# Last phase of a four-layer graph network on one core: fewer node blocks beside the relation stage, a second place for normalised rows, a second PSUM bank for messages

## The chip, the cores and the metric

The program runs on one core of a Trainium2 chip. The metric is the device time of one execution in microseconds (us). Before the change the median of three runs is 3071.49 us (3066.27 to 3076.2). The profile shows one execution, which took 3071.59 us; its span, from the first instruction to the last, is 3069.9 us.

## The reference, cut to what matters

There are 50,000 nodes with 128 float32 features and 12,500 edges with a source node, a destination node and one of four relations. Four layers follow each other, each of the form "x = x + layer(relu(layernorm(x)))". The third and the fourth layer, which the last phase of the kernel computes, are:

```python
# layer 2 (relations): m is the source's message, gamma and beta come from the destination
hW = einsum('nd,rdo->rno', h, W_rel);  hF = einsum('nd,rdo->rno', h, film_rel)
m = hW[etypes, src]; fw = hF[etypes, dst]
m = relu(fw[:, :128] * m + fw[:, 128:])
x = x + segment_sum(m, dst) + h_bias + h @ loop_w
# layer 3: sum of the sources' rows, and the node's own row
x = x + segment_sum(h[src], dst) @ W_neigh.T + b_neigh + h @ W_self.T + b_self
```

A node that is nobody's destination needs neither sum, only the two products with loop_w and W_self. The kernel therefore computes those two products for all nodes, and computes the rows of edge sources and destinations apart; the destinations' final rows are scattered over the node results at the end.

## The kernel before, in words

The kernel has three phases, and the change touches only the last (`third_phase`, from about 1878 us of the span on). It has two strands of work.

The first is the **edge strand**, a sequence of stages, in blocks of 512 rows (448 for destinations) of 4 tiles:
- `f` (`Film`, lines 1778 to 1986), the relation stage: 25 blocks. POOL gathers the sources' rows by indirect DMA, SP loads the destinations' rows. For each of the two (k = 0 sources, k = 1 destinations) it takes the layer norm (DVE statistics, ACT square root at line 224 and normalisation at line 246), transposes on PE (`turn`, line 1950), copies the transpose out of PSUM on ACT (`lift`, line 1917), multiplies on DVE with a mask for each of four relations (`mask`, line 1884) and multiplies on PE with the relations' weights (line 1971 for sources, line 1981 for destinations) and with loop_w (`update`, line 1961).
- `totals4`, a check for long runs of equal destinations, in one step.
- `d2`, the first side stage: 28 blocks, in which PE sums messages of equal destinations (`multiply`, line 618) into PSUM bank `p_u`, and DVE adds the node's row (`finish`, line 498).
- `s3`, the source stage: 25 blocks. Load, gather, layer norm, transpose (line 603), `lift` (571), a product with W_neigh into PSUM bank `p_m` (`compose`, line 629), copy out on ACT (`send`, line 577), store.
- `totals5`, and `d3`, the last side stage: 28 blocks, ending in a scatter by indirect DMA on POOL (line 448).

The second is the **node strand**, `n` (`LastNodes`, from line 1989): 98 blocks of 512 nodes. For each layer k = 0, 1: statistics, normalisation into the buffer `hn[k]` (ACT `apply`, line 246, four instructions), transposes on PE (`turn`, line 2087, four) into the one PSUM bank `n_t`, copy out on ACT (`lift`, line 2067), a product on PE (`multiply`, a bias matmul at line 2096 and eight at 2098, into `n_y0` or `n_y1`), and the sum with x on DVE (line 2048). `DN = 1` means one buffer `hn[k]` for each layer.

The order of instructions on each engine is written out by a planner. Each stage has a number of **places** (blocks times stride, plus its longest lag): `f` 25 x 2 + 14 = 64, `d2` 32, `s3` 35, `n` 98 + 16 = 114. `weave` walks over the plan; at a stage's place p each step of lag l handles block (p - l) / stride. `woven` (line 2182) puts the node places among the edge places: a stage gets node places in proportion to its number of places times a figure in `each` (line 2355), and all 114 are used up by the end of `totals5`. With the sum 64 x 7 + 8 + 32 x 3 + 35 x 5 + 8 = 735, `f` gets 69 node places (1.09 beside each of its own), `totals4` 1, `d2` 15 (0.47), `s3` 27 (0.78) and `totals5` 2. Every engine, SP's queue of DMA issues too, goes through the plan in this order and waits where a semaphore is not yet there.

At a node place ACT issues lift(1), apply(0), lift(0), apply(1), for different blocks (lags 13, 5, 6, 11), and PE issues turn(0), multiply(0), multiply(1), turn(1) (lags 6, 7, 14, 12). The waits among them: `turn` waits for the `lift` that emptied the bank `n_t` last; `lift` waits for its `turn`; and `apply(k, b)` waits until the block that held the buffer has been transposed:

```python
            if b >= self.DN:
                act.wait_ge(self.turned[k], b - self.DN + 1)
```

With DN = 1 that is block b - 1, whose `turn` stands at the same place on PE.

In `s3`, `compose(b)` waits for `send(b - 1)`, since there is one bank `p_m`. `Film`'s and `s3`'s buffers share one SBUF tensor, `arena`, of 41 blocks of columns.

Of the kernel before, what the change touches and what calls it, by code (L numbers as in the profile page):

```python
# [10 lines left out]
ACT = mybir.ActivationFunctionType  # L11

P = 128
TPB = 4
BLK = P * TPB
# [24 lines left out]
class Bench:  # L40


    def __init__(self, nc, name):
        self.nc, self.name, self.ctx, self.used = nc, name, ExitStack(), []
# [62 lines left out]
def flat(ap):  # L107
    return ap.rearrange("p t d -> p (t d)")


def tiles(ap, width=P):
    return ap.rearrange("p (t d) -> p t d", d=width)
# [169 lines left out]
class RowStage(Stage):  # L282
# [3 lines left out]
    def __init__(self, w, c, e, name, rows, count, *, before=None, source=None, fetch=None, mend=None, keep=None,  # L286
                 norm=True, extra=None, sums=None, update=None, bias=None, relu=False, out=None,
                 message=None, message_scale=None, message_bias=None, message_out=None, total=None, normed_out=None, scatter=None,
                 scatter_after=None, power=False):
        self.w, self.c, self.e, self.rows, self.count, self.nc = w, c, e, rows, count, w.nc  # L290
        self.before, self.source, self.fetch, self.mend, self.keep, self.norm, self.extra = (
            before, source, fetch, mend, keep, norm, extra)
        self.sums, self.update, self.bias, self.relu, self.out = sums, update, bias, relu, out
        self.message, self.message_scale, self.message_bias, self.message_out = message, message_scale, message_bias, message_out
        self.total, self.normed_out, self.scatter, self.scatter_after, self.power = total, normed_out, scatter, scatter_after, power
        self.updates = update is not None or sums is not None
        if source is not None:
            self.loaded = e.landing("loaded", e.DX, count)
        if fetch is not None or mend is not None:
            self.brought = e.landing("brought", e.DX, count, TPB)  # L300
        if extra is not None:
            self.extra_loaded = e.landing("extra", e.DR, count)
        if sums is not None:
            self.window_loaded = e.landing("window", e.DW, count)
        if keep is not None:
            self.kept = e.landing("kept", e.DX, count)
        if self.updates:
            self.stored = e.landing("stored" if scatter is None else "scattered", e.DY, count, 1 if scatter is None else TPB)
            self.y_ready = e.tally("y", count)
        if message is not None:  # L310
            self.msg_stored = e.landing("sent", e.DY, count)
            self.msg_ready, self.messaged = e.tally("msg", count), e.tally("messaged", count)
        if self.updates:
            self.multiplied = e.tally("mult", count)
        self.last_use = self.messaged if message is not None else self.multiplied
        self.turns = update is not None or message is not None
        if self.turns:
            self.turned, self.hT_ready = e.tally("turned", count), e.tally("hT", count)
        if norm:
            self.ln, self.norm_ready = Moments(w, e.ln, f"{name}_ln", count, rows=rows, tally=e.tally), e.tally("norm", count)  # L320
        if total is not None:
            self.ln2 = Moments(w, e.ln, f"{name}_ln2", count, rows=rows, tally=e.tally)
            self.normed, self.summed = e.tally("normed", count), e.tally("summed", count)
            self.normed_stored = e.landing("normed_stored", e.DH, count)
        self.wide_send = message_bias is not None or message_scale is not None
        self.bring_lag = 1 if mend is not None else 0
        self.first = self.bring_lag + 2
        self.turn_lag = self.first + 3 if norm else self.first
        self.mult_lag = self.turn_lag + 2 if self.turns else self.first
        self.last_lag = self.mult_lag + (4 if total is not None else 2)  # L330
# [18 lines left out]

    def cols(self, t):  # L350
        return slice(t * self.rows, (t + 1) * self.rows)

    def finished(self, eng):

# [107 lines left out]
    def vector(self, dve):  # L462
        nc, e, c = self.nc, self.e, self.c
# [37 lines left out]
        def send(b):  # L501
            self.messaged.wait(dve, b + 1)
            if b >= e.DY:
                self.msg_stored.wait(dve, b - e.DY)
            if self.message_bias is not None:
                by, op = over_tiles(self.message_bias, self.rows), ALU.add
            else:
                by, op = self.message_scale[0:self.rows, b * TPB:(b + 1) * TPB].unsqueeze(2).to_broadcast([self.rows, TPB, P]), ALU.mult
            nc.vector.tensor_tensor(self.msg(b), tiles(e.p_m[0:self.rows, :]), by, op).then_inc(self.msg_ready.sem, 1)

        def statistics2(b):
            self.y_ready.wait(dve, b + 1)
# [17 lines left out]
        f, m = self.first, self.mult_lag  # L530
# [14 lines left out]
    def scalar(self, act):  # L545
        nc, e = self.nc, self.e

        def apply(b):
            self.input_ready(act, b)
            if b >= e.DH:  # L550
                self.turned.wait(act, b - e.DH + 1)
            self.ln.apply(act, self.hn(b), self.x(b), b).then_inc(self.norm_ready.sem, 1)

        def deviation(b):
            self.ln.deviation(act, b)

        def deviation2(b):
            self.ln2.deviation(act, b)

        def apply2(b):  # L560
            self.y_ready.wait(act, b + 1)
            if b >= e.DH:
                self.summed.wait(act, b - e.DH + 1)
                self.normed_stored.wait(act, b - e.DH)
            self.ln2.apply(act, e.hn[0:self.rows, b % e.DH], self.y(b), b).then_inc(self.normed.sem, 1)

        def lift(b):
            self.turned.wait(act, b + 1)
            if b >= e.DH:
                self.last_use.wait(act, b - e.DH + 1)  # L570
            nc.scalar.activation(self.hT(b), e.p_t[:, 0:self.rows * TPB], ACT.Copy).then_inc(self.hT_ready.sem, 1)  # L571

        def send(b):
            self.messaged.wait(act, b + 1)
            if b >= e.DY:
                self.msg_stored.wait(act, b - e.DY)
            nc.scalar.activation(flat(self.msg(b)), e.p_m[0:self.rows, :], ACT.Copy).then_inc(self.msg_ready.sem, 1)

        steps = []
        if self.turns:  # L580
            steps.append((self.turn_lag + 1, lift))
        if self.message is not None and not self.wide_send:
            steps.append((self.mult_lag + 1, send))
        if self.norm:
            steps.append((self.first + 2, apply))
            if not self.power:
                steps.append((self.first, deviation))
        if self.total is not None:
            steps += [(self.mult_lag + 3, apply2), (self.mult_lag + 1, deviation2)]
        return steps  # L590

    def tensor(self, pe):
        nc, e, c = self.nc, self.e, self.c
# [29 lines left out]

        def compose(b):
            self.hT_ready.wait(pe, b + 1)
            if b >= 1:
                self.msg_ready.wait(pe, b)
            for t in range(TPB):
                last = nc.tensor.matmul(e.p_m[0:self.rows, t * P:(t + 1) * P], self.hT(b)[:, self.cols(t)], self.message,  # L629
                                        start=True, stop=True)  # L630
            last.then_inc(self.messaged.sem, 1)

# [122 lines left out]
class FirstNodes(Stage):  # L755


    DX, DY, DH, D2, G = 13, 5, 2, 4, 2
# [1019 lines left out]
class Film(Stage):  # L1778
# [3 lines left out]
    DX, DD, DR, DN, DH, DY = 7, 6, 3, 2, 2, 2  # L1782
# [206 lines left out]
class LastNodes(Stage):  # L1989


    DX, D3, DY, DN, DH = 9, 7, 3, 1, 2

    def __init__(self, w, c, count, source, out, tail, banks):
        self.w, self.c, self.nc, self.count, self.source, self.out, self.tail = w, c, w.nc, count, source, out, tail
# [336 lines left out]
def third_phase(nc, c, args, dram, out):  # L2332
    with Bench(nc, "c") as w:
# [1 line left out]
        c.weights_in(w, names)  # L2335
        p_f = w.ps("p_f", (P, 2 * BLK))
        p_t, p_u, p_m, n_t, n_y0, n_y1 = (w.ps(n) for n in ("p_t", "p_u", "p_m", "n_t", "n_y0", "n_y1"))
        arena = w.sb("arena", [P, 41 * BLK])
        film_room = Room(arena[:, :])
        regs, sums = {}, Totals.semaphores(w)  # L2340
        E, D, N = c.tiles // TPB, c.side_tiles // TPB, c.node_blocks
# [4 lines left out]
        e = EdgeBuffers(w, Room(arena[:, :]), p_t, p_u, p_m)  # L2346
# [5 lines left out]
        st["n"] = LastNodes(w, c, N, dram.n_x2, out, c.tail, (n_t, n_y0, n_y1))  # L2352
        st["d3"] = RowStage(w, c, e, "d3", SIDE, D, before=st["s3"], source=dram.d_x3, extra=dram.d_x3, sums=c.msg,
                            update=W["W_self"], bias=B["b_last"], scatter=out, scatter_after=st["n"].finished)
        each = {"weights": 0, "f": 7, "totals4": 8, "d2": 3, "s3": 5, "totals5": 8, "d3": 5}
        edge = [(name, len(places(name, st[name])), each[name], None) for name in ("weights", "f", "totals4", "d2", "s3", "totals5", "d3")]
        plan = woven(edge, len(places("n", st["n"])), "n", "totals5")
        run_phase(w.block(), plan, st)
# [89 lines left out]
```

## Time and profile before

| | |
|---|---|
| median of 3 runs | 3071.49 us |
| the profiled execution | 3071.59 us, span 3069.9 us |
| PE busy | 2386.7 us, 78% of the span |
| DVE busy | 2189.0 us, 71% |
| ACT busy | 1760.8 us, 57% |
| POOL busy | 1234.2 us, 40% |
| mean granted TensorE clock | 0.914 of 2.4 GHz |

The busy figures are means over the whole span. The stretches of the last phase that the change is about can be told by their PE lines: the relation stage's matmuls run from about 1936 to 2548 us, the first side stage's from 2592 to 2676, the source stage's products from 2736 to 2897, and the last side stage follows until the end. Between them lie the stretches in which one stage drains and the next fills. The chain that ended last, at the very end, is POOL's scatter at line 448. An idle time marked "issue" is one for which the profile shows no releaser.

### The profile page before, as it was taken

The page shows a single profiled execution, that of the slowest core. Times are in us where ns is not written, and L with a number is a line of the kernel's source. Part 1 is how long each engine was busy: PE and PEld are TensorE (multiplying, and loading weights), DVE is VectorE, ACT ScalarE, POOL GpSimd, SP SyncE. Part 2 cuts the span into 40 slices and gives each one's busy share as a digit, 9 for nine tenths or more (in the row PEclk, how much of TensorE's full clock was granted, in tenths as well). Part 3 has the DMA queues.
Part 4 walks back from the last instruction along what each step waited for, and adds up shares of the span by engine and source line. Part 5 has one row for each costly group of instructions (what it writes and reads, how often), then busy time and mean ns, then how long its engine had stood idle before and what let it go on. Part 6 is the DMA issues. An engine that isn't in the chain of part 4 may idle for free. (4 is left out here: it accounts for less than half of the span.)

```text
span 3069.9 us, 51910 instructions
## 1 busy us (share of the span) xinstructions
PE 2386.7 (78%) x14795; PEld 1929.8 (63%) x14940; DVE 2189.0 (71%) x8469; ACT 1760.8 (57%) x4428; POOL 1234.2 (40%) x1193
## 2 busy tenths in 40 slices
PE   4678827777779678999999993798988897866573
PEld 0256616666678555667776662687878786755563
DVE  7889937776446369988888996777777765765451
ACT  0269926676336367665555663565565556677641
POOL 5767777501730188321111224643333000065076
PEclk9989968989999799999999996899999999988887
DMA  2477728987889845544444443343343335943482
GB/s 75 120 221 216 223 61 239 282 232 215 232 220 285 223 142 170 168 148 137 137 137 130 150 138 118 98 122 109 98 126 100 105 93 147 293 120 112 126 214 79
DMA packets 626104, 488.23 MB, mean 159 GB/s; under 512 B 51242, under 2 KB 514597, under 8 KB 625812
## 3 DMA queue, kind: packets, MB, share of 16 engines
q1 hardware_dynamic: 593044, 453.29, 50.2%
q0 software_dynamic: 32768, 31.53, 4.5%
q8 instruction: 124, 2.03, 0.3%
q14 instruction: 168, 1.38, 0.1%
HBM read 291.59 MB, written 213.95 MB: 165 GB/s over the span
## 5 line engine op out<-in xcount | busy, mean ns | idle before, releaser
L246 ACT ACTIVATE c_n_hn<-c_n_x,c_n_ln_shift,c_n_ln_rstd 128x128 f32<-128x128 f32 x784 | 322.7, 482 | 252.3 <-issue 245.2
L234 POOL TENSOR_TENSOR b_g_ln_rstd<-b_g_ln_var,minus_half 128x4 f32<-128x4 f32 x126 | 154.8, 1229 | 490.4 <-DVE b_g_ln_var L218 490.4
L437 POOL DMA_INDIRECT c_arena<-d_x,at_src x100 | 99.6, 996 | 373.5 <-DMA c_arena<-s_x 347.7
L2087 PE MATMUL c_n_t<-ident,c_n_hn 128*128 128x128 f32 x784 | 133.5, 298 | 149.4 <-ACT c_n_hT L2067 108.1
L1884 DVE SCALAR_TENSOR_TENSOR c_arena<-c_arena 128x512 f32<-128x512 int32 x200 | 124.9, 686 | 145.4 <-ACT c_arena L1917 145.4
L1759 PE MATMUL b_p_y<-b_center,b_g_eT 128*128 128x128 f32 x1008 | 198.9, 279 | 5.8 <-DVE b_g_eT L1597 5.8
L1700 ACT ACTIVATE b_g_zn<-b_p_y,b_g_ln_rstd 128x128 f32<-128x128 f32 x504 | 143.7, 371 | 102.1 <-POOL b_g_ln_rstd L234 102.0
L2087 PEld LDWEIGHTS c_n_t<-ident,c_n_hn 128*128 128x128 f32 x784 | 95.7, 152 | 168.9 <-issue 158.2
L1760 PE MATMUL b_p_y<-b_center,b_g_nT 128*128 128x128 f32 x1008 | 195.8, 276 | 0.0
L437 POOL DMA_INDIRECT b_e_x<-d_x,at_src x100 | 111.8, 1118 | 200.0 <-DMA b_e_x<-s_x 172.5
L1854 POOL DMA_INDIRECT c_arena<-n_x,src_row x100 | 106.5, 1065 | 212.5 <-DVE c_arena L1892 175.0
L1981 PE MATMUL c_p_f<-c_w_w_film,c_arena 128*128 128x256 f32 x800 | 176.8, 379 | 0.0
L437 POOL DMA_INDIRECT a_e_x<-d_h,at_src x100 | 99.6, 996 | 188.4 <-DMA a_e_x<-s_h 160.1
L1759 PEld LDWEIGHTS b_p_y<-b_center,b_g_eT 128*128 128x128 f32 x1008 | 152.8, 190 | 31.9 <-DVE b_g_eT L1597 28.3
L194 DVE BATCH_NORM_STATS2 c_n_ln_stats<-c_n_x 128x6 f32<-128x128 f32 x784 | 160.8, 277 | 11.7 <-DMA c_n_x<-n_x 11.5
L1681 ACT ACTIVATE b_g_zT<-b_p_z,g_all 128x512 f32<-128x512 f32 x126 | 85.1, 676 | 143.8 <-PE b_p_z L1743 75.8
L246 ACT ACTIVATE a_n_hn<-a_n_x,a_n_ln_shift,a_n_ln_rstd 128x128 f32<-128x128 f32 x392 | 160.4, 483 | 7.6 <-DVE a_n_ln_shift L240 7.6
L1981 PEld LDWEIGHTS c_p_f<-c_w_w_film,c_arena 128*128 128x128 f32 x800 | 150.1, 190 | 19.4
L246 ACT ACTIVATE a_n_h<-a_n_y,a_n_ln_shift,a_n_ln_rstd 128x128 f32<-128x128 f32 x392 | 160.3, 482 | 0.0
L1760 PEld LDWEIGHTS b_p_y<-b_center,b_g_nT 128*128 128x128 f32 x1008 | 152.5, 190 | 0.0
L621 PE MATMUL a_e_p_y<-a_w_W,a_e_hT 128*112 128x128 f32 (+1 forms) x848 | 147.1, 287 | 2.6 <-DVE a_e_y L496 1.3
L448 POOL DMA_INDIRECT out<-c_arena,write_at x112 | 105.5, 942 | 98.7 <-DVE c_arena L498 66.7
(280 smaller groups left out, 7514.2 us busy)
## 6 DMA issues: line engine op xcount, KB each, us to landing
n_x<-a_n_y SPq DMA_DIRECT2D x98, 256.0 KB, 4.1
n_h<-a_n_h SPq DMA_DIRECT2D x98, 256.0 KB, 3.8
b_g_h<-n_h SPq DMA_DIRECT2D x98, 256.0 KB, 3.0
b_g_x<-n_x SPq DMA_DIRECT2D x98, 256.0 KB, 3.6
n_x<-b_g_y SPq DMA_DIRECT2D x98, 256.0 KB, 2.0
c_n_x<-n_x SPq DMA_DIRECT2D x98, 256.0 KB, 3.1
a_n_x<-in_x SPq DMA_DIRECT2D x97, 256.0 KB, 4.1
out<-c_n_y SPq DMA_DIRECT2D x97, 256.0 KB, 3.3
```

Of the source, the lines that this page charges most:

```text
L194: last = self.nc.vector.bn_stats(self.m.stats[0:self.rows, b % self.depth, t], x[:, t])
L234: self.nc.gpsimd.tensor_tensor(self.part(self.m.rstd, b)[:, 0], self.part(self.m.var, b)[:, 0], minus_half[0:self.rows, :], ALU.pow).then_ ...
L246: last = self.nc.scalar.activation(out[:, t], x[:, t], ACT.Relu, bias=self.column(self.m.shift, b, t), scale=self.column(self.m.rstd, b, t))
L437: nc.gpsimd.indirect_dma_start(out=self.x(b)[:, t], out_offset=None, in_=table, in_offset=bass.IndirectOffsetOnAxis(ap=column(b * TPB + t) ...
L621: last = nc.tensor.matmul(to, self.hT(b)[:, self.cols(t)], self.update, start=False, stop=t == TPB - 1)
L1700: last = nc.scalar.activation(self.zn[0:n, i % self.GD, t], self.p_y[i % 2][0:n, t * P:(t + 1) * P], ACT.Copy, scale=self.ln.m.rstd[0:n, i ...
L1759: nc.tensor.matmul(to, self.eT[:, i % self.ED, part], c.center[:, :], start=True, stop=False)
L1760: last = nc.tensor.matmul(to, self.nT[:, i % self.ND, part], c.center[:, :], start=False, stop=True)
L1854: nc.gpsimd.indirect_dma_start(out=self.xs[:, b % self.DX, t], out_offset=None, in_=self.table, in_offset=bass.IndirectOffsetOnAxis(ap=c.s ...
L1884: last = nc.vector.scalar_tensor_tensor(self.hm[k][:, q], self.rel[:, b % self.DR], float(q), self.hT[k][:, b % self.DH], ALU.is_equal, AL ...
L1981: last = nc.tensor.matmul(self.p_f[:, t * 2 * P:(t + 1) * 2 * P], self.hm[1][:, q, t * P:(t + 1) * P], c.weights["w_film"][:, q * 2 * P:(q ...
L2087: last = nc.tensor.transpose(self.p_t[:, t * P:(t + 1) * P], self.hn[k][:, b % self.DN, t], c.ident[:, :])
```

## The change

Three edits, all in the last phase. `each["f"]` goes from 7 to 4. The sum becomes 543, and the node places are divided anew: `f` 53 (0.84 beside each of its own places), `totals4` 2, `d2` 20 (0.63), `s3` 37 (1.05), `totals5` 2. `DN` goes from 1 to 2, so `apply(k, b)` waits for the transpose of block b - 2; the two blocks of columns that this takes come out of `arena`, which goes from 41 to 39. And where a stage only sends messages and has a bank `p_y` (that is `s3` alone; its `p_y` is `p_u`), its products go to `p_m` and `p_u` in turn, and `compose(b)` waits for `send(b - 2)`.

```diff
+        self.banks = 1 if self.updates or e.p_y is None else 2
...
+    def p_m(self, b):
+
+        return (self.e.p_m, self.e.p_y)[b % self.banks]
...
-            nc.scalar.activation(flat(self.msg(b)), e.p_m[0:self.rows, :], ACT.Copy).then_inc(self.msg_ready.sem, 1)
+            nc.scalar.activation(flat(self.msg(b)), self.p_m(b)[0:self.rows, :], ACT.Copy).then_inc(self.msg_ready.sem, 1)
...
-            if b >= 1:
-                self.msg_ready.wait(pe, b)
+            if b >= self.banks:
+                self.msg_ready.wait(pe, b - self.banks + 1)
             for t in range(TPB):
-                last = nc.tensor.matmul(e.p_m[0:self.rows, t * P:(t + 1) * P], self.hT(b)[:, self.cols(t)], self.message,
+                last = nc.tensor.matmul(self.p_m(b)[0:self.rows, t * P:(t + 1) * P], self.hT(b)[:, self.cols(t)], self.message,
                                         start=True, stop=True)
...
-    DX, D3, DY, DN, DH = 9, 7, 3, 1, 2
+    DX, D3, DY, DN, DH = 9, 7, 3, 2, 2
...
-        arena = w.sb("arena", [P, 41 * BLK])
+        arena = w.sb("arena", [P, 39 * BLK])
...
-        each = {"weights": 0, "f": 7, "totals4": 8, "d2": 3, "s3": 5, "totals5": 8, "d3": 5}
+        each = {"weights": 0, "f": 4, "totals4": 8, "d2": 3, "s3": 5, "totals5": 8, "d3": 5}
```

## Rows read from the trace of the kernel before

**Rows 1.** Busy time of each engine in six stretches of the last phase
```profile
core 0: us, PE busy (x) PEld busy (x) DVE busy (x) ACT busy (x) POOL busy (x), PEclk, DMA share, GB/s
1936.00:2548.00 612.00, 540.37 (x3552) 497.16 (x3606) 445.40 (x1712) 363.31 (x915) 174.31 (x167) 0.94 0.37 107
2548.00:2592.00 44.00, 28.18 (x186) 25.50 (x188) 23.39 (x105) 28.75 (x72) 0.00 (x0) 0.88 0.48 129
2592.00:2676.00 84.00, 71.28 (x546) 63.34 (x554) 62.53 (x243) 55.92 (x143) 0.00 (x0) 1.00 1.03 290
2676.00:2736.00 60.00, 35.49 (x202) 32.23 (x205) 38.59 (x204) 39.57 (x105) 36.44 (x37) 0.80 0.44 129
2736.00:2897.00 161.00, 106.64 (x697) 96.19 (x705) 76.65 (x401) 121.22 (x309) 63.15 (x64) 0.88 0.36 109
2897.00:3069.90 172.90, 90.69 (x592) 80.23 (x590) 63.44 (x337) 61.01 (x168) 105.46 (x112) 0.79 0.63 155
```
**Rows 2.** Node `apply` groups on ACT in 1936:2548, 2592:2676, 2736:2897: busy, mean | idle before
```profile
L246 ACT ACTIVATE c_n_hn<-c_n_x,c_n_ln_shift,c_n_ln_rstd 128x128 f32<-128x128 f32 x432 | 177.9, 482 | 149.8 <-issue 144.8 <-PE c_n_t L2087 5.0
...
L246 ACT ACTIVATE c_n_hn<-c_n_x,c_n_ln_shift,c_n_ln_rstd 128x128 f32<-128x128 f32 x104 | 42.8, 482 | 28.5 <-issue 28.5
...
L246 ACT ACTIVATE c_n_hn<-c_n_x,c_n_ln_shift,c_n_ln_rstd 128x128 f32<-128x128 f32 x112 | 46.1, 482 | 35.0 <-issue 32.9 <-PE c_n_t L2087 2.1
```
**Rows 3.** Timeline of ACT in the relation stage: start, us, instruction, [idle before]
```profile
2200.58 0.20 ACT L224 ACTIVATE c_f_ln_root<-c_f_ln_var 128x4 f32<-128x4 f32 x1 [1.63 <-DVE c_f_ln_var L218]
2200.69 0.58 ACT L2067 ACTIVATE c_n_hT<-c_n_t 128x512 f32<-128x512 f32 x1
2202.78 1.65 ACT L246 ACTIVATE c_n_hn<-c_n_x,c_n_ln_shift,c_n_ln_rstd 128x128 f32<-128x128 f32 x4 [1.50 <-issue]
...
2205.72 1.65 ACT L246 ACTIVATE c_n_hn<-c_n_x,c_n_ln_shift,c_n_ln_rstd 128x128 f32<-128x128 f32 x4 [0.82 <-issue]
2207.27 0.57 ACT L1917 ACTIVATE c_arena<-c_p_t 128x512 f32<-128x512 f32 x1
...
2211.93 0.20 ACT L224 ACTIVATE c_f_ln_root<-c_f_ln_var 128x4 f32<-128x4 f32 x1 [2.55 <-DVE c_f_ln_var L218]
```
**Rows 4.** Timeline of PE over the same block
```profile
2200.76 1.05 PE L1961 MATMUL c_p_u<-c_w_loop_w,c_arena 128*128 128x128 f32 x8
...
2202.09 0.60 PE L2087 MATMUL c_n_t<-ident,c_n_hn 128*128 128x128 f32 x4
...
2205.00 0.63 PE L2087 MATMUL c_n_t<-ident,c_n_hn 128*128 128x128 f32 x4
2205.47 3.74 PE L1971 MATMUL c_p_m<-c_w_w_rel,c_arena 128*128 128x128 f32 x32
...
2212.77 1.09 PE L2087 MATMUL c_n_t<-ident,c_n_hn 128*128 128x128 f32 x4 [2.02 <-ACT c_n_hT L2067]
...
2217.55 7.07 PE L1981 MATMUL c_p_f<-c_w_w_film,c_arena 128*128 128x256 f32 x32
2224.67 1.05 PE L1961 MATMUL c_p_u<-c_w_loop_w,c_arena 128*128 128x128 f32 x8
```
**Rows 5.** DVE's masks: one in the timeline, and their group over 1936:2548
```profile
2207.88 2.50 DVE L1884 SCALAR_TENSOR_TENSOR c_arena<-c_arena 128x512 f32<-128x512 int32 x4 [2.07 <-ACT c_arena L1917]
...
L1884 DVE SCALAR_TENSOR_TENSOR c_arena<-c_arena 128x512 f32<-128x512 int32 x195 | 121.8, 686 | 144.4 <-ACT c_arena L1917 144.4
```
**Rows 6.** Groups of PE over 1936:2548: destinations' products and node transposes
```profile
L1981 PE MATMUL c_p_f<-c_w_w_film,c_arena 128*128 128x256 f32 x800 | 176.8, 379 | 0.0
...
L2087 PE MATMUL c_n_t<-ident,c_n_hn 128*128 128x128 f32 x428 | 71.3, 293 | 61.3 <-ACT c_n_hT L2067 57.8 <-issue 1.2
```
**Rows 7.** Group of the first side stage's sums on PE, 2592:2676
```profile
L618 PE MATMUL c_p_u<-c_arena,same 128*112 128x128 f32 x224 | 30.9, 281 | 11.8 <-DVE c_arena L498 11.8
```
**Rows 8.** Source stage, 2736:2897: groups of `compose` on PE and `send` on ACT
```profile
L629 PE MATMUL c_p_m<-c_w_W_neigh,c_arena 128*128 128x128 f32 x200 | 34.8, 330 | 0.1
...
L577 ACT ACTIVATE c_arena<-c_p_m 128x512 f32<-128x512 f32 x25 | 14.6, 582 | 2.8 <-PE c_p_m L629 2.7
```

More of the change, by code:

```diff
@@ L508, in send @@
                 by, op = self.message_scale[0:self.rows, b * TPB:(b + 1) * TPB].unsqueeze(2).to_broadcast([self.rows, TPB, P]), ALU.mult
-            nc.vector.tensor_tensor(self.msg(b), tiles(e.p_m[0:self.rows, :]), by, op).then_inc(self.msg_ready.sem, 1)
+            nc.vector.tensor_tensor(self.msg(b), tiles(self.p_m(b)[0:self.rows, :]), by, op).then_inc(self.msg_ready.sem, 1)
         def statistics2(b):
```

## The prediction

> **What bounds the kernel now.** I read the busy time by stretch first, then, in each stretch, what ACT and PE waited for, then the timeline of one block. The relation stage is the largest stretch: 612 us [rows 1], 25 blocks (800 matmuls at line 1981, 32 a block), with 107 node transposes of four, that is 53.5 node blocks [rows 6]. PE is busy for 540 of the 612 us at a granted clock of 0.94 [rows 1], which looks like a bound, but the timeline shows a ring that runs through ACT. At a node place ACT copies a transpose out (2200.69 to 2201.27), then stands for 1.50 us and starts to normalise at 2202.78, 0.09 us after PE's transposes (2202.09 + 0.60 = 2202.69) [rows 3, 4]. The second normalisation starts at 2205.72, again 0.09 us after transposes (2205.00 + 0.63) [rows 3, 4]. That is `apply` waiting for the one `hn` buffer. Only then can ACT do the relation stage's `lift` (2207.27), which DVE's masks wait for (2.50 us of them from 2207.88) [rows 3, 5]; ACT's square root waits 2.55 us for DVE's statistics behind those masks, and only after it (2211.93) comes the next node's `lift` [rows 3], for which PE has stood idle 2.02 us [rows 4]. Over the stretch: ACT idle 149.8 us before 108 normalisations, 1.39 us each [rows 2]; DVE idle 144.4 us before masks [rows 5]; PE idle 61.3 us before node transposes [rows 6].
>
> In the first side stage ACT's busy time and its idle time before `apply` make up the whole: 55.9 + 28.5 = 84.4 of 84 us [rows 1, 2]. In the source stage 121.2 + 35.0 + 2.8 (before `send`) = 159 of 161 us [rows 1, 2, 8]. So both run at ACT's pace, a quarter to a third of it this wait.
>
> **The change part by part.** All sums are against the profiled execution, 3071.6 us, which is the median of the runs (3071.5) to 0.1 us.
>
> *The relation stage (second buffer and fewer nodes).* With two buffers `apply(b)` asks for the transpose of b - 2, which PE did a place earlier, so both waits go. What is late next is PE itself. The block from 2200.76 to 2224.67 lasts 23.91 us with two nodes [rows 4]: the relation work is 1.33 us (to 2202.09), 5.28 (from 2205.47 until the idle 2.02 us before 2212.77) and 7.12 (from 2217.55), sum 13.73; a node is 3.38 (2202.09 to 2205.47), the other one 4.78 because it began at half speed, and 2.02 is idle. For the stretch before that gives 25 x 13.73 + 53.5 x 3.38 = 524 us of PE work; the other 88 of the 612 us are idle time and slow clock. After, the nodes inside it are 50 places x 0.84 = 42, and the work 343 + 142 = 485 us. Below that the stretch can't go. The ring is now shorter than PE: a place took 612 / 50 = 12.24 us with 1.07 nodes; a node is about 4.2 us on ACT (two copies of about 0.55 and two normalisations of 1.55, as from 2205.72 to 2207.27 [rows 3]) and 2.8 us of waits (149.8 / 53.5), so the rest is 12.24 - 1.07 x 7.0 = 4.75, and without waits and with 0.84 nodes a place needs 8.3 us, against PE's 485 / 50 = 9.7. Some unevenness stays, since places of PE take about 8 and 12 us in turn; I keep two fifths of the 88 us, 35, because PE's idle time before node transposes was 61 of them and most of it answers to the ring. That makes 520 us: **-92**. Bounds: 485 (-127), or all of the 88 us kept, 573 (-39).
>
> The clock is part of that. After the 2.02 us gap the same four transposes took 1.09 us instead of 0.60, and the first side stage, where PE stands idle for only 13 of 84 us in short pieces, had a granted clock of 1.00 [rows 1, 4]. The Trainium skill, "TensorE: Matmul & The Clock Gate", section "What's actually happening", says that the low clock is the default and that activity lifts it; the trace agrees. By that rule alone the slow part, 88 - 61 = 27 us, would go whole and two fifths of the idle 61, 24, would stay: 509 us, -103 instead of -92.
>
> *Relation stage drains, side stage fills (44 us, 2548 to 2592).* Node places here: 4 of the drain x 0.84, 2 at `totals4`, 2 x 0.63, together 6.6, before 6.3. ACT paces them, before 44 / 6.3 = 7.0 us each; without the waits 4.2, and I take 4.7 since PE runs cold between short pieces: 31 us, **-13**. Floor: the messages' last store and the reload of windows have to fit in; bounds -20 and +2.
>
> *First side stage (84 us).* 0.63 instead of 0.47 nodes beside 28 places: 17.6 instead of 13.1. ACT needs 17.6 x 4.2 = 74 us, so PE is late next: 17.6 x 3.38 = 59, sums 31 [rows 7], and each side block that follows another directly waits for DVE to empty `p_u` (11.8 us for about 15 [rows 7], 0.8 each, 10 left: 8): 98, less some overlap, 96: **+12**. The data of 4.5 more nodes (0.52 MB each, in and out) at 290 GB/s, where the DMA share is already 1.03 [rows 1], is 8 us, within that. Bounds: +8, and 4.5 x 6.4 us (84 / 13.1) = +29 if the old pace stays.
>
> *Side stage drains, source stage fills (60 us).* 4 x 0.63 + 8 x 1.05 = 10.9 nodes instead of 8.1, at 5 us instead of 7.4: 54, **-6**; bounds -12 and +20.
>
> *Source stage (161 us).* At the first product the node strand stands at place 75 + 8 x 1.05 = 83.4 instead of 85 + 8 x 0.78 = 91.2. Blocks still to be normalised are 98 - 83.4 + 5 = 20 for the first layer (lag 5) and + 11 = 26 for the second, 45 or 46 against 28 before (112 instructions [rows 2]): 17 more half nodes at 2.15 us of ACT: 121 + 36 = 157 us busy. The 35 us of waits go; about 9 us of others (for the banks, for `send`) stay: 166, **+5**. Bounds: -5, and 157 + 45 x 1.25 = 213, +52, if `apply` still waits.
>
> *Two banks.* PE idles 0.1 us before `compose`, ACT 2.8 before `send` [rows 8]; at most the last blocks, with no node between, gain. **0**, bounds -3 and 0. The banks and `arena` cost no instruction. SP's and POOL's issues are the same ones at other places; POOL's gathers have slack, busy 174 of 612 us [rows 1]. The last side stage (172.9 us [rows 1]) is not touched.
>
> Sum: -92 - 13 + 12 - 6 + 5 = -94: 3071.6 - 94 = 2977.6, **2978 us**.
>
> **The rivals.** *Smaller gain: ACT, DVE and PE hand over so tightly that the relation stage keeps nearly all of its 88 us elsewhere* (masks queued behind `lift`). For it: DVE's 144 us before masks [rows 5] is a wait as long as ACT's. Against: those masks wait for ACT, which is what the buffer frees. Price: 573 us there, -39, and the rest as summed, -2: 3031; with part of the 88 us gone, 3000 to 3031, and with a source stage at +20, up to 3050.
>
> *The other side: the wait is not for the buffer.* If what ACT waits for ("issue" in the rows) is DVE's shift or something else that a second buffer leaves, a node keeps its 7.0 us, and nodes only move: relation stage 50 x (4.75 + 0.84 x 7.0) = 532, -80; drain +2, side stage +29, filling 10.9 x 7.4 = 81, +21, source stage +52. Sum +24: 3096. It decides as soon as the waits stay above about 1 us for each `apply`, since the stages that receive the 16 nodes have ACT as their bound and pay all of it. Against: the 0.09 us after PE's transposes, twice in one block [rows 3, 4].
>
> *No change.* The second buffer frees half of the waits and moving the nodes gives it back: within 9 us of 3071.
>
> **How the numbers follow.** Forecast (2935 to 3000) 0.62; smaller gain (3000 to 3050) 0.25; no change 0.05; slower 0.08. About 0.3%, 9 us, is what a measurement of this kernel can tell. Faster 0.87, same 0.05, slower 0.08. Range: the low end is the relation stage at its floor (-127), the drain near its own (-18) and the rest as summed, 3071.6 - 127 - 18 + 11 = 2938; the high end takes in most of the smaller gain, 3035. The likeliest case has both ends on the faster side.
>
> **What would show it.** ACT's idle time before node normalisations falls from 149.8 us to under 40 in the relation stage and from 28.5 and 35.0 to under 10 in the others; the stretch from the first line 1971 to the last line 1961 is about 520 us, with PE idle under 35 us before node transposes and a clock above 0.95; line 618 takes about 96 us from first to last in the first side stage; the products at line 629 about 166 us. The prediction is wrong if ACT still stands before `apply`, if the relation stage stays above 570 us, or if the source stage grows by more than 25 us.

## The result and the profile after

The changed kernel takes 2911.2 us (median of four runs, 2907.81 to 2913.9) against 3073.55 (median of the four runs of before beside them): a ratio of 0.9475, interval 0.9455 to 0.9495. The forecast was 2978, and its low end 2938: faster, as said, but by 162 us instead of 94, and so below that low end. The profiled execution of after took 2907.81 us, its span is 2906.1.

Line numbers of after stand five above those of before in this part of the code: 1971 is now 1976, 1981 is 1986, 2067 is 2072, 2087 is 2092, 618 is 623, 629 is 634 (and so on: 1884 is 1889, 1917 is 1922). First the busy time by stage, as in [rows 1], with each stretch cut at the stage's own first and last instruction (relation, drain, first side stage, filling, source, last). Two ends are a little late: the relation stretch's by 0.5 to 0.8 us in every kernel alike, and the source stretch's, here alone, by 0.8 us, so that the source stage itself (its last product ends at 2729.7) takes 149.5 us:

```profile
core 0: us, PE busy (x) PEld busy (x) DVE busy (x) ACT busy (x) POOL busy (x), PEclk, DMA share, GB/s
1928.80:2405.10 476.30, 464.98 (x3260) 431.91 (x3260) 401.37 (x1489) 300.91 (x771) 185.46 (x168) 1.00 0.42 122
2405.10:2432.70 27.60, 22.02 (x178) 20.08 (x177) 22.71 (x105) 27.08 (x72) 0.00 (x0) 1.00 0.61 170
2432.70:2525.20 92.50, 83.19 (x669) 75.79 (x668) 77.17 (x319) 74.99 (x192) 0.00 (x0) 1.00 1.03 295
2525.20:2580.20 55.00, 39.63 (x300) 35.42 (x299) 49.27 (x251) 51.39 (x139) 34.90 (x36) 0.97 0.63 181
2580.20:2730.50 150.30, 110.04 (x879) 100.42 (x878) 103.19 (x534) 147.06 (x387) 64.63 (x65) 1.00 0.47 141
2730.50:2906.10 175.60, 89.09 (x601) 78.05 (x599) 64.16 (x338) 60.91 (x168) 105.60 (x112) 0.80 0.60 153
```

The reader is to see two things. In the relation stage PE is busy for 465 of 476 us and its granted clock is 1.00, the upper of its two levels (2.4 GHz), where it was 0.94 [rows 1]. In the source stage ACT is busy for 147 of the stretch's 150 us. Each of the two now has one engine that hardly stands; before, neither had.

The groups of instructions that answer to [rows 2, 5, 6, 7] (busy, mean ns | idle before), first the relation stage, then the first side stage (139 normalisations), then the source stage (168):

```profile
L246 ACT ACTIVATE c_n_hn<-c_n_x,c_n_ln_shift,c_n_ln_rstd 128x128 f32<-128x128 f32 x324 | 132.6, 483 | 0.0
L2072 ACT ACTIVATE c_n_hT<-c_n_t 128x512 f32<-128x512 f32 x80 | 46.9, 586 | 57.0 <-PE c_n_t L2092 57.0
L1889 DVE SCALAR_TENSOR_TENSOR c_arena<-c_arena 128x512 f32<-128x512 int32 x196 | 122.5, 687 | 40.0 <-ACT c_arena L1922 40.0
L224 ACT ACTIVATE c_f_ln_root<-c_f_ln_var 128x4 f32<-128x4 f32 x44 | 9.0, 205 | 96.8 <-DVE c_f_ln_var L218 96.8
L2092 PE MATMUL c_n_t<-ident,c_n_hn 128*128 128x128 f32 x320 | 48.4, 274 | 3.9 <-ACT c_n_hT L2072 3.8
L2101 PE MATMUL c_n_y<-bias_h_bias,unit_rows 128*128 128x512 bf16 x42 | 15.9, 378 | 7.4 <-DVE c_n_x L2053 7.4
...
L246 ACT ACTIVATE c_n_hn<-c_n_x,c_n_ln_shift,c_n_ln_rstd 128x128 f32<-128x128 f32 x139 | 57.0, 483 | 0.0
L623 PE MATMUL c_p_u<-c_arena,same 128*112 128x128 f32 x224 | 30.8, 280 | 9.3 <-DVE c_arena L503 9.2
...
L246 ACT ACTIVATE c_n_hn<-c_n_x,c_n_ln_shift,c_n_ln_rstd 128x128 f32<-128x128 f32 x168 | 73.8, 604 | 0.0
L2072 ACT ACTIVATE c_n_hT<-c_n_t 128x512 f32<-128x512 f32 x45 | 31.4, 697 | 2.0 <-PE c_n_t L2092 2.0
...
L582 ACT ACTIVATE c_arena<-c_p_m 128x512 f32<-128x512 f32 x13 | 8.8, 680 | 0.3 <-PE c_p_m L634 0.3
L582 ACT ACTIVATE c_arena<-c_p_u 128x512 f32<-128x512 f32 x12 | 8.4, 696 | 0.2 <-PE c_p_u L634 0.2
```

ACT's wait before `apply` was 149.8, 28.5 and 35.0 us [rows 2]; it is 0.0 in all three. The masks' wait fell from 144.4 to 40.0 [rows 5], PE's before node transposes from 61.3 to 3.9 [rows 6]; the sums of the first side stage still wait for DVE, 9.3 us after 11.8 [rows 7]. ACT still stands in the relation stage, but now before `lift`, for PE's transposes (57.0 us): at the node places it has turned from the engine that is waited for into the one that waits. Its longest wait there, 96.8 us before the square root for DVE's statistics, was there before too, and is no shorter:

```profile
L224 ACT ACTIVATE c_f_ln_root<-c_f_ln_var 128x4 f32<-128x4 f32 x44 | 9.0, 205 | 92.9 <-DVE c_f_ln_var L218 92.9
```

It bounds nothing now, since PE stands for only 476.3 - 465.0 = 11.3 us of the stage.

One place of a node in the relation stage, ACT and then PE:

```profile
2190.56 1.64 ACT L246 ACTIVATE c_n_hn<-c_n_x,c_n_ln_shift,c_n_ln_rstd 128x128 f32<-128x128 f32 x4
2193.86 0.60 ACT L2072 ACTIVATE c_n_hT<-c_n_t 128x512 f32<-128x512 f32 x1 [1.67 <-PE c_n_t L2092]
2194.35 1.64 ACT L246 ACTIVATE c_n_hn<-c_n_x,c_n_ln_shift,c_n_ln_rstd 128x128 f32<-128x128 f32 x4
2196.08 0.58 ACT L1922 ACTIVATE c_arena<-c_p_t 128x512 f32<-128x512 f32 x1
```

```profile
2184.77 7.07 PE L1986 MATMUL c_p_f<-c_w_w_film,c_arena 128*128 128x256 f32 x32
...
2193.22 0.60 PE L2092 MATMUL c_n_t<-ident,c_n_hn 128*128 128x128 f32 x4
...
2194.98 1.05 PE L2103 MATMUL c_n_y<-c_w_W_self,c_n_hT 128*128 128x128 f32 x8
2195.87 0.60 PE L2092 MATMUL c_n_t<-ident,c_n_hn 128*128 128x128 f32 x4
2196.31 3.74 PE L1976 MATMUL c_p_m<-c_w_w_rel,c_arena 128*128 128x128 f32 x32
```

Set these beside [rows 3, 4]. ACT has ended its first normalisation 1.67 us before `lift` can begin, so the rows are there when PE asks; its second normalisation follows a copy with no bracket behind it. PE runs from block to block without a bracket, the second transposes at 2195.87 take 0.60 us, and the node costs it 2193.22 to 2196.31 = 3.09 us.

The stages of every kernel run, in us of its profiled execution, cut in the same way ("side" is the first side stage with the filling behind it; the time ahead of the relation stage is left out):

| kernel | relation | drain | side | source | last | span |
|---|---|---|---|---|---|---|
| before | 614.5 | 42.7 | 144.0 | 160.1 | 173.7 | 3069.9 |
| after | 476.3 | 27.6 | 147.5 | 149.5 | 176.4 | 2906.1 |
| e1_buffer | 524.3 | 27.9 | 126.4 | 120.9 | 174.2 | 2900.4 |
| e2_fewer | 526.8 | 47.4 | 191.3 | 212.4 | 175.5 | 3079.4 |
| e3_banks | 614.3 | 42.6 | 143.9 | 160.5 | 174.9 | 3064.8 |
| e4_one_bank | 476.0 | 27.6 | 147.3 | 150.3 | 176.1 | 2905.5 |
| e5_first_only | 521.1 | 42.2 | 187.1 | 199.1 | 175.6 | 3059.3 |
| e6_second_only | 503.8 | 34.2 | 161.9 | 167.4 | 175.6 | 2977.8 |
| e8_f3 | 457.0 | 27.8 | 158.2 | 164.3 | 178.2 | 2917.1 |
| e9_send_dve | 475.4 | 27.6 | 147.6 | 140.1 | 175.8 | 2893.8 |
| e10_send_lift_dve | 475.8 | 27.5 | 146.0 | 140.2 | 176.4 | 2893.0 |
| e11_send_f7 | 525.0 | 27.8 | 126.4 | 113.5 | 175.5 | 2895.1 |

The relation stage starts between 1926 and 1935 us without regard to what was changed (1928.6 in e3_banks, which is as slow as before), so the 6 us by which after starts it earlier are not counted as an effect of the change.

### The profile page after: what moved, and what is told of

It is laid out like the page before. It is cut to its first block and busy times, and to the rows that moved or that the text cites. A ratio compares the mean times of both kernels' runs of the same rounds, so it can differ in the third digit from the quotient of the medians.

```text
span 2906.1 us, 52054 instructions
## 1 busy us (share of the span) xinstructions
PE 2331.7 (80%) x14940; PEld 1877.0 (65%) x14940; DVE 2191.1 (75%) x8469; ACT 1749.0 (60%) x4428; POOL 1242.2 (43%) x1193
## 5 line engine op out<-in xcount | busy, mean ns | idle before, releaser
L442 POOL DMA_INDIRECT c_arena<-d_x,at_src x100 | 99.5, 995 | 306.0 <-DMA c_arena<-s_x 280.7
L2092 PE MATMUL c_n_t<-ident,c_n_hn 128*128 128x128 f32 x784 | 120.8, 277 | 91.8 <-ACT c_n_hn L246 48.3
L2072 ACT ACTIVATE c_n_hT<-c_n_t 128x512 f32<-128x512 f32 x196 | 120.0, 612 | 79.3 <-PE c_n_t L2092 79.2
L1868 POOL DMA_INDIRECT c_arena<-d_x,at_src x100 | 108.9, 1089 | 99.9 <-DMA c_arena<-n_x,src_row 77.0
```

Of the source, the lines that this page charges most:

```text
L442: nc.gpsimd.indirect_dma_start(out=self.x(b)[:, t], out_offset=None, in_=table, in_offset=bass.IndirectOffsetOnAxis(ap=column(b * TPB + t) ...
L2072: nc.scalar.activation(self.hT[k][:, b % self.DH], self.p_t[:, :], ACT.Copy).then_inc(self.hT_ready[k], 1)
L2092: last = nc.tensor.transpose(self.p_t[:, t * P:(t + 1) * P], self.hn[k][:, b % self.DN, t], c.ident[:, :])
```

## The experiments

The theory (A in the texts on record): the wait for the one `hn` buffer set the pace of every stage; with a second place each stage runs at the pace of its busiest engine, and the other two parts of the change are worth little. The rivals are in the texts.

**The second place alone.**

```
-    DX, D3, DY, DN, DH = 9, 7, 3, 1, 2
+    DX, D3, DY, DN, DH = 9, 7, 3, 2, 2
...
-        arena = w.sb("arena", [P, 41 * BLK])
+        arena = w.sb("arena", [P, 39 * BLK])
```

> The kernel before with the second buffer for normalised rows alone (node places as before, one message bank). Theory A (the buffer is the gain; moving nodes only shifts work between stages that then have a full engine): relation stage 25 x 13.8 + 53.5 x 3.09 = 510 us, source stage at ACT's busy time, about 122 us instead of 160, the two fills together some 25 us shorter; in all about 2905 to 2925 us, as good as the changed kernel. Theory B (the buffer and the moving of nodes are each worth about half): about 2990 us.

Measured: 2904.1 us, ratio 0.9472 (0.9456 to 0.9488), the ratio of after within the intervals. Its windows over relation and source stage, and the groups of the relation stage:

```profile
core 0: us, PE busy (x) PEld busy (x) DVE busy (x) ACT busy (x) POOL busy (x), PEclk, DMA share, GB/s
1926.70:2451.00 524.30, 506.28 (x3569) 472.78 (x3623) 448.07 (x1715) 358.31 (x923) 187.49 (x169) 1.00 0.42 125
2605.30:2726.20 120.90, 88.87 (x689) 80.15 (x698) 79.23 (x416) 116.86 (x307) 72.76 (x73) 1.00 0.48 144
```

```profile
L246 ACT ACTIVATE c_n_hn<-c_n_x,c_n_ln_shift,c_n_ln_rstd 128x128 f32<-128x128 f32 x436 | 178.4, 483 | 0.0
L2087 PE MATMUL c_n_t<-ident,c_n_hn 128*128 128x128 f32 x432 | 65.3, 274 | 7.3 <-ACT c_n_hT L2067 7.2
```

With the same 432 node transposes (54 nodes) in the relation stage as before, the wait before `apply` is 0.0 here too, the transposes take 274 ns instead of 293 [rows 6], and the stage is 90 us shorter. The one edit gives the whole gain. (Of the texts' figures, the source stage came out at 120.9 us for 122; the relation stage, 524.3, is 14 us above the 510 expected.) The smaller `arena` that goes with it is not the cause: e3_banks below has it too, and gains nothing.

**Fewer node blocks alone.**

```
-        each = {"weights": 0, "f": 7, "totals4": 8, "d2": 3, "s3": 5, "totals5": 8, "d3": 5}
+        each = {"weights": 0, "f": 4, "totals4": 8, "d2": 3, "s3": 5, "totals5": 8, "d3": 5}
```

> The kernel before with 53 instead of 69 node places beside the relation stage, one buffer for normalised rows, one message bank. Theory A: a node keeps its pace of about 7 us in every stage, so what the relation stage saves (about 80 us) the later stages pay: between 3060 and 3100 us. Theory B: about 2990 us.

Measured: 3084.46 us, ratio 1.0058 (1.0042 to 1.0075): no gain, and slower by 0.6%. Windows over relation and source stage, and the `apply` groups of the relation stage (321) and the source stage (168):

```profile
core 0: us, PE busy (x) PEld busy (x) DVE busy (x) ACT busy (x) POOL busy (x), PEclk, DMA share, GB/s
1926.00:2452.80 526.80, 480.81 (x3209) 443.78 (x3259) 399.28 (x1488) 304.32 (x767) 176.79 (x168) 0.97 0.37 110
2691.50:2903.90 212.40, 143.56 (x858) 129.85 (x871) 101.95 (x518) 150.29 (x386) 60.29 (x61) 0.83 0.32 98
```

```profile
L246 ACT ACTIVATE c_n_hn<-c_n_x,c_n_ln_shift,c_n_ln_rstd 128x128 f32<-128x128 f32 x321 | 132.3, 482 | 115.1 <-issue 106.8 <-PE c_n_t L2087 8.2
...
L246 ACT ACTIVATE c_n_hn<-c_n_x,c_n_ln_shift,c_n_ln_rstd 128x128 f32<-128x128 f32 x168 | 69.2, 482 | 57.1 <-issue 52.9 <-PE c_n_t L2087 4.3
```

A node keeps its wait wherever it stands: 115.1 us over 80 `apply` are 1.43 each, against 1.39 before [rows 2]. The relation stage gets 88 us shorter, and the stages that take the nodes up give 104 back (drain 5, side and filling 47, source 52). This is the prediction's rival "nodes only move", which priced these four stretches at 532, 46, 194 and 213 us and found 526.8, 47.4, 191.3 and 212.4. Its prices were right; its condition did not hold for the whole change.

**The banks alone, and the change without them.** Both are after with one or two lines put back (the first keeps the arena at 39 blocks):

```
-        each = {"weights": 0, "f": 4, "totals4": 8, "d2": 3, "s3": 5, "totals5": 8, "d3": 5}
+        each = {"weights": 0, "f": 7, "totals4": 8, "d2": 3, "s3": 5, "totals5": 8, "d3": 5}
...
-    DX, D3, DY, DN, DH = 9, 7, 3, 2, 2
+    DX, D3, DY, DN, DH = 9, 7, 3, 1, 2
```

> The kernel before with two message banks in the source stage alone. Theory A: no change, 3070 us within 3. Rival: PE's products no longer wait for the copies and the source stage shortens by 25 copies of 0.5 us, 12 us.

```
-        self.banks = 1 if self.updates or e.p_y is None else 2
+        self.banks = 1
```

> The changed kernel with one message bank. Theory A: as the changed kernel, 2911 us within 3. Rival: in the changed kernel ACT leaves no slack in the source stage, so a PE product that waits for its copy makes ACT wait too: up to 25 x 0.5 = 12 us slower.

Measured: 3066.66 us, ratio 0.9995 (0.9985 to 1.0004), and 2905.88 us, ratio 0.947 (0.9455 to 0.9486). The second bank does nothing, neither in a source stage that waits for `hn` (160.5 us) nor in one that runs at ACT's pace (150.3 us with one bank, 149.5 with two). Of `compose` in e4_one_bank:

```profile
L634 PE MATMUL c_p_m<-c_w_W_neigh,c_arena 128*128 128x128 f32 x200 | 28.1, 283 | 0.3 <-ACT c_arena L582 0.3
```

The one bank costs PE 0.3 us of idle time before these products, and no more. The Trainium skill, "Perfetto Trace Analysis", section "Matmuls", advises to rotate independent groups of matmuls through PSUM banks, so that the emptying of one lies beside the matmuls of the next; this case's runs show no gain from it (0.9995 and 0.947 against 0.9475). The likely reason, read from PE's timelines and tested by no run, is that node products already stand between one message block and the next.

**Two places for one of the two layers.** After, with a ring size for each layer:

```
-    DX, D3, DY, DN, DH = 9, 7, 3, 2, 2
+    DX, D3, DY, DH = 9, 7, 3, 2
+    DNS = (2, 1)
...
-            if b >= self.DN:
-                act.wait_ge(self.turned[k], b - self.DN + 1)
-            self.lns[k].apply(act, self.hn[k][:, b % self.DN], self.x(k, b), b).then_inc(self.norm_ready[k], 1)
+            if b >= self.DNS[k]:
+                act.wait_ge(self.turned[k], b - self.DNS[k] + 1)
+            self.lns[k].apply(act, self.hn[k][:, b % self.DNS[k]], self.x(k, b), b).then_inc(self.norm_ready[k], 1)
```

and the same in the ring itself and in the transposes. The second kernel has (1, 2).

> The changed kernel with two buffers for the first layer's normalised rows and one for the second's, so one of the two waits at a node place comes back. Theory A (the relation stage has a threshold: once the ring through ACT and DVE is shorter than PE's work, further waits cost nothing; the source stage, where ACT is always full, pays each wait): ring 0.84 x (4.26 + 1.3) + 4.75 = 9.4 us a place against PE's 9.5, so relation stage 480 to 490 us instead of 476, source stage about 180 instead of 150, fills 25 us longer: about 2970 us. Theory B (each wait costs its length everywhere): relation stage about 501 us, total about 2998 us.

> The changed kernel with one buffer for the first layer's normalised rows and two for the second's. The same as with the first layer's second buffer alone by both theories: theory A about 2970 us with the relation stage at 480 to 490, theory B about 2998 us with it at 501.

Measured: 3055.94 us, ratio 0.9956 (0.9938 to 0.9974), and 2977.05 us, ratio 0.9694 (0.9665 to 0.9723). The first is a miss for both theories: nearly nothing is gained. The second came near the 2970 of theory A, but by luck: its relation stage, 503.8 us, is what theory B said (501) and not A's 480 to 490, and its source stage, 167.4, is 13 us below A's 180. Beside e2_fewer, which has the same node places and one buffer for each layer, e5_first_only is 20 us shorter and e6_second_only 102, together 122, where both buffers give 173. So the two waits are no two terms of a sum. ACT and PE in e5_first_only (where the node lines stand one further down: 2073, 2093):

```profile
2200.44 0.58 ACT L2073 ACTIVATE c_n_hT<-c_n_t 128x512 f32<-128x512 f32 x1
2200.92 1.64 ACT L246 ACTIVATE c_n_hn<-c_n_x,c_n_ln_shift,c_n_ln_rstd 128x128 f32<-128x128 f32 x4
2202.47 0.60 ACT L2073 ACTIVATE c_n_hT<-c_n_t 128x512 f32<-128x512 f32 x1
2205.17 1.65 ACT L246 ACTIVATE c_n_hn<-c_n_x,c_n_ln_shift,c_n_ln_rstd 128x128 f32<-128x128 f32 x4 [2.10 <-PE c_n_t L2093]
2206.72 0.57 ACT L1922 ACTIVATE c_arena<-c_p_t 128x512 f32<-128x512 f32 x1
```

```profile
2201.83 0.60 PE L2093 MATMUL c_n_t<-ident,c_n_hn 128*128 128x128 f32 x4
...
2204.48 0.60 PE L2093 MATMUL c_n_t<-ident,c_n_hn 128*128 128x128 f32 x4
```

The first layer's `apply` now starts at once, but the second one's still asks for the second layer's transposes, which PE does last in the node (2204.48 to 2205.08; `apply` starts 0.09 us later). Before, a block stood 1.50 and 0.82 us [rows 3]; here it stands 2.10 in one piece, and `lift` of the relation stage, which the masks wait for, comes 6.28 us after the node's first copy (2200.44 to 2206.72), hardly sooner than the 6.58 of before [rows 3]. The groups of the relation stage (first layer only, then second layer only, in two fences) say the same for the whole of it:

```profile
L246 ACT ACTIVATE c_n_hn<-c_n_x,c_n_ln_shift,c_n_ln_rstd 128x128 f32<-128x128 f32 x324 | 133.0, 482 | 92.9 <-issue 52.5 <-PE c_n_t L2093 40.4
L1889 DVE SCALAR_TENSOR_TENSOR c_arena<-c_arena 128x512 f32<-128x512 int32 x196 | 122.4, 687 | 96.8 <-ACT c_arena L1922 96.8
```

```profile
L246 ACT ACTIVATE c_n_hn<-c_n_x,c_n_ln_shift,c_n_ln_rstd 128x128 f32<-128x128 f32 x321 | 131.8, 481 | 92.6 <-issue 84.2 <-PE c_n_t L2093 8.4
L1889 DVE SCALAR_TENSOR_TENSOR c_arena<-c_arena 128x512 f32<-128x512 int32 x196 | 122.4, 687 | 74.9 <-ACT c_arena L1922 74.9
```

In the relation stage one wait of two removed takes ACT's idle time from 115.1 us (e2_fewer) to 93 in either case: a fifth, not a half. Only the second removed takes the rest. That the second layer's place is worth more there (503.8 against 521.1 us) fits the masks' wait (74.9 against 96.8): its `apply` is the one just ahead of `lift`. That is read from the traces; no run here tests it alone.

It is also the smaller part: 17 of the 81 us between the two kernels. The source stage has no masks, and there the two places differ by 32 us. Its `apply` groups (first layer only, then second layer only):

```profile
L246 ACT ACTIVATE c_n_hn<-c_n_x,c_n_ln_shift,c_n_ln_rstd 128x128 f32<-128x128 f32 x168 | 69.1, 485 | 48.7 <-issue 44.5 <-PE c_n_t L2093 4.2
...
L246 ACT ACTIVATE c_n_hn<-c_n_x,c_n_ln_shift,c_n_ln_rstd 128x128 f32<-128x128 f32 x168 | 69.0, 483 | 15.9 <-issue 15.9
```

Of the 57.1 us of e2_fewer the first layer's place takes 8, the second's 41. The wait that is left in e5_first_only is for the transposes that PE does last in a node. So there the one place does most of the work, and the other little until it is joined.

**ACT relieved in the source stage.** If ACT bounds that stage, work taken off it must shorten it. After, with the 25 copies of the messages on DVE (cut to the copy; the step also moves from ACT's list of steps to DVE's):

```
+            if not self.wide_send:
+                nc.vector.tensor_copy(flat(self.msg(b)), self.p_m(b)[0:self.rows, :]).then_inc(self.msg_ready.sem, 1)
+                return
```

> The changed kernel with the source stage's 25 copies of messages out of PSUM done by DVE instead of ACT. If ACT alone is the bound of the source stage (147 of 150 us busy, DVE 103): 25 x 0.48 = 12 us shorter, about 2899 us. Rival (the handover sets the pace: the copy now stands behind the node strand's sums on DVE, which wait for PE): no gain, 2911 us or above.

and with that stage's 25 copies of transposes on DVE as well (both kinds are then gone from ACT; again cut to the copy):

```
+        def lift(b):
+            self.turned.wait(dve, b + 1)
+            if b >= e.DH:
+                self.last_use.wait(dve, b - e.DH + 1)
+            nc.vector.tensor_copy(self.hT(b), e.p_t[:, 0:self.rows * TPB]).then_inc(self.hT_ready.sem, 1)
```

> As before with the message copies on DVE, and the source stage's 25 copies of transposes on DVE too. ACT would have 147 - 24 = 123 us, DVE 103 + 50 x 0.69 = 138, so DVE becomes the bound: about 138 to 142 us for the stage, 2899 to 2903 us in all, not better than the message copies alone. Rival (ACT alone counts): 2887 us.

Measured: 2897.11 us, ratio 0.9437 (0.9409 to 0.9464), and 2897.75 us, ratio 0.9441 (0.9416 to 0.9465). The source stage of e9_send_dve:

```profile
core 0: us, PE busy (x) PEld busy (x) DVE busy (x) ACT busy (x) POOL busy (x), PEclk, DMA share, GB/s
2577.90:2718.00 140.10, 108.45 (x860) 99.73 (x872) 117.33 (x559) 134.97 (x362) 64.77 (x66) 1.00 0.50 151
```

It is 10 us shorter (25 copies of 0.48 us from start to start are 12), and ACT stays its busiest engine. The second step frees as much again on ACT and gains nothing, 140.2 us: DVE and ACT are then about even (131.1 and 126.2 us busy), and neither is full; what bounds the stage there stays open. Both kernels lie ahead of before and after. The interval of the first and that of after overlap a little, but the 10 us are seen in the stage itself.

**How many nodes beside the relation stage.** After with the weight 3 instead of 4, and e9_send_dve with 7:

```
-        each = {"weights": 0, "f": 4, "totals4": 8, "d2": 3, "s3": 5, "totals5": 8, "d3": 5}
+        each = {"weights": 0, "f": 3, "totals4": 8, "d2": 3, "s3": 5, "totals5": 8, "d3": 5}
```

> The changed kernel with still fewer node blocks beside the relation stage (weight 3 instead of 4), about 36 inside it instead of 40. Theory A (with the second place every stage runs at the pace of its busiest engine, PE in the relation stage, ACT in the source stage, so that moved node work costs in the one what it saves in the other): relation stage 476 - 4 x 3.1 = 464 us or a little more, first side stage and its filling +3, source stage 150 + some 10, sum within 6 us of the changed kernel, 2905 to 2915. Theory B (fewer nodes beside the relation stage is a gain by itself, which the weight 4 had not used up): relation stage 464, the others unchanged, 2895 or less.

> The second place, the two banks and the message copies of the source stage on DVE instead of ACT, with the old number of node blocks beside the relation stage (weight 7). Theory A (the weight trades PE time in the relation stage, 48 us, for ACT time in the source stage; with the copies gone from ACT the source stage is nearer to PE, so the trade is about even): source stage 121 - 10 = 111 us, relation stage 524, about 2890 to 2897, the same as with weight 4 within 6 us. Theory B (moving the nodes is worth something once ACT in the source stage is relieved): 2905 or more.

Measured: 2912.31 us, ratio 0.9491 (0.9473 to 0.9508), and 2898.86 us, ratio 0.9454 (0.9438 to 0.947). Both times are those of their neighbours within the error, though the relation stage of e8_f3 came out 7 us under what was expected, its first side stage and filling 8 over and its source stage 4 over. From e1_buffer to after the relation stage gives 48.0 us and side, filling and source stage take 21.1 + 28.6 = 49.7; from after to e8_f3 it gives 19.3 and they take 10.7 + 14.8 = 25.5. Once no stage waits for `hn`, the weight is a trade at par.

## Why the direction held and the size did not

Predicted and measured change of each stretch, against the stages of before:

| stretch | predicted | measured |
|---|---|---|
| relation stage | -92 | -138.2 |
| drain and filling behind it | -13 | -15.1 |
| first side stage | +12 | +10.6 |
| filling of the source stage | -6 | -7.1 |
| source stage | +5 | -10.6 |
| last stage | 0 | +2.7 |
| ahead of the relation stage | 0 | -6.1 (not counted as an effect) |
| sum | -94 | -163.8 |

**The mechanism held.** Both waits were for the one buffer: `apply` waits 0.0 us in all three stages, and the one edit alone gives the gain. Drain, first side stage, filling, last stage and the two banks came out within 3 us of their terms (the drain at a clock of 1.00, where its term had counted on a slow one).

**The relation stage was mis-sized by 44 us (520 against 476.3; cut exactly, the stage of before is 2.5 us longer, which makes the 46 of the table), at two steps.** "I keep two fifths of the 88 us, 35" was a share that no row gives. What stays beyond PE's work is 476.3 - (343 + 40 x 3.09) = 9 us by that working; measured, PE is idle for 11.3 us, 7.4 before the first layer's sums and 3.9 before node transposes. The idle time went nearly whole, and the slow clock with it: in [rows 4] the transposes behind the 2.02 us gap took 1.09 us, and e1_buffer, with the nodes of before and no gap of PE above 1.3 us in the stage, has a clock of 1.00. The split of the 88 us into 61 of idle time and 27 of slow clock was off as well. From before to e1_buffer, with the same node transposes, PE's idle time falls from 614.5 - 542.9 = 71.6 to 18.0 us, by 53.6, and its busy time by 36.6: that is the slow clock's part. Second, "Below that the stretch can't go", 485 us, was no floor. The 3.38 us for a node were taken from 2202.09 to 2205.47 in [rows 4], a place in which PE itself had stood a little: from the first to the second transposes it is 2.91 us there and 2.65 in after, and those transposes cost 0.03 more. Without that a node is 3.09 us. And the transposes of after (320 for 40 nodes) show two nodes fewer than the 42 summed. The two make 42 x 0.29 + 2 x 3.09 = 18 us, the remainder 35 - 9 = 26. The low end of the range, 2938, rested on that floor.

The Trainium skill, "TensorE: Matmul & The Clock Gate", section "What's actually happening", says that activity releases the throttle; the trace agrees: 1.00 in the relation stage against 0.94. The prediction had the sum by that rule, -103, beside its own -92; the rule's part, the slow clock going whole, is what happened, while the 24 us of idle time that this sum kept did not stay.

**The source stage was mis-sized by 16 us (166 against 149.5; cut exactly, the stage of before is 0.9 us shorter).** "About 9 us of others stay" was about half of it: ACT has 0.3 us and 0.2 us before its copies of messages and 2.0 before those of node transposes. "17 more half nodes" were 14 (168 normalisations are 42, not 45), and a half node is 2.02 us of ACT, not 2.15. With these, 121.2 + 14 x 2.02 = 149.5, which is what was measured. ACT is the bound there, as said, but with nothing to add.

**Of what was to show it,** ACT's idle time, the clock, PE's idle time (3.9 us) and the first side stage (96 predicted, 92.5) came out; the 520 us and the 166 us did not. The rival of nodes that only move was priced well, as e2_fewer shows, and is what the change would have done without its second place. The rival of a smaller gain rested on the handing over between ACT, DVE and PE; the masks' wait did stay in part (40.0 us), but PE no longer waits for it.

**In the experiments** the theory failed at one step: it gave each layer's wait a price of its own, the same for both. e5_first_only shows that the one wait can take up the time of the other, and e6_second_only that the two layers' places are not worth the same.

## What to carry to other kernels

When an engine waits in every block for a buffer that another engine frees late, price the stretch after the fix at the busy time of the next engine, counted from instructions that themselves hold no wait and at the full clock, and keep a remainder only if a row shows its cause. Waits in series on one engine can be nearly one wait: taking one away may move its time to the other (20 us gained of 173 here, and 102 with the other one), so judge the set. Moving work between stages pays only while the stages differ in what a unit of it costs; once each is full with its own engine, the split is nearly free to choose, and the gain lies in taking work off the engine that is full (10 us here, from ACT to DVE).

## What the runs showed that was not expected

In after's source stage, where ACT does not stand from 2577 to 2702 us, the recorded durations of its instructions grow while their starts keep their pace. ACT's timeline of after there, two places 27 us apart:

```profile
2639.12 0.71 ACT L576 ACTIVATE c_arena<-c_p_t 128x512 f32<-128x512 f32 x1
2639.60 0.71 ACT L582 ACTIVATE c_arena<-c_p_m 128x512 f32<-128x512 f32 x1
...
2666.00 0.76 ACT L576 ACTIVATE c_arena<-c_p_t 128x512 f32<-128x512 f32 x1
2666.48 0.77 ACT L582 ACTIVATE c_arena<-c_p_m 128x512 f32<-128x512 f32 x1
```

A copy is written down with 0.71 us and then with 0.77, yet the next instruction starts 0.48 us after it in both places; in the relation stage of after a copy is recorded with 0.60 us and followed after 0.49 (2193.86 to 2194.35). The growth is even: copies are recorded with 0.60 us at 2577 and 0.83 at 2702, and with 0.60 again behind the first gap of ACT, 0.81 us before 2703.64. The Trainium skill, "ScalarE: Activation LUTs", section "What ACT_TABLE_LOAD costs", says that ACTIVATEs back to back overlap by about 93 ns; the trace agrees in the relation stage (0.60 - 0.49 = 0.11 us), and differs here, where the overlap in the records is 0.23 to 0.29 us at these two places and growing. The mean of a group (604 ns for a normalisation, 482 before [rows 2]) then tells of the length of the record, not of a slower engine, and a sum over an ACT that is full is to be made from starts.
